# Stage semaphores cleared by four engines, and a block of memsets moved, in a three-layer graph network

## What was changed

The clears of the set are dealt in turn to SP, ACT, DVE and PE, a quarter each, inside the same block. At the head of `aggregate` the block of memsets is now built for sage alone and holds only the two memsets of DVE there; the memset of `carry` in it is gone (the one at the end of each round stays). The zeros of `er_x` are written once, by DVE in sage's last block, behind a wait for the stores that read the buffer.

```diff
--- before.py
+++ after.py
@@ -118,8 +118,23 @@
             with nc.Block() as block:
                 @block.sync
                 def _(sp):
-                    for handle in shared:
+                    for handle in shared[0::4]:
                         sp.sem_clear(handle)
+
+                @block.scalar
+                def _(act):
+                    for handle in shared[1::4]:
+                        act.sem_clear(handle)
+
+                @block.vector
+                def _(dve):
+                    for handle in shared[2::4]:
+                        dve.sem_clear(handle)
+
+                @block.tensor
+                def _(pe):
+                    for handle in shared[3::4]:
+                        pe.sem_clear(handle)
 
         def dram(name, shape, dt=F32):
             return nc.dram_tensor(name, shape, dt, kind="Internal").ap()
@@ -731,18 +746,12 @@
                           "node_xin", "node_xout", "node_hout", "node_zout"):
                     sm(n)
 
-            with nc.Block() as block:
-                @block.vector
-                def _(dve):
-                    if not gat:
+            if not gat:
+                with nc.Block() as block:
+                    @block.vector
+                    def _(dve):
                         nc.vector.memset(slots[:, :, :, D:D + 1], 1.0)
                         nc.vector.memset(node_z[:, :, :], 1.0)
-                    else:
-                        nc.vector.memset(er_x[:, :], 0.0)
-
-                @block.gpsimd
-                def _(pool):
-                    pool.memset(carry[:, :], NEG)
 
             def slot(c):
                 return c % SLOTS
@@ -1834,6 +1843,8 @@
                         means(dve, 0, ends_at, True)
                         x1_norm(dve, 0)
                         z_tails(dve, 0, ends_at)
+                        dve.wait_ge(s["node_hout"], 16 * PAIRS)
+                        nc.vector.memset(er_x[:, :], 0.0)
 
                     @block.tensor
                     def _(pe):
```

## What the kernel has to compute

```python
h = jnp.maximum(_layernorm(x), 0.0)
h_neigh = segment_sum(h[src], dst) / jnp.maximum(deg, 1.0)[:, None]
x = x + h @ W_self.T + b_self + h_neigh @ W_neigh.T         # sage
h = jnp.maximum(_layernorm(x), 0.0)
for (W, al, ar, b) in layers:                                # gat0, gat1, 4 heads of 64
    z = (h @ W).reshape(n, 4, 64)
    e = leaky_relu((z * al).sum(-1)[src] + (z * ar).sum(-1)[dst], 0.2)
    alpha = segment_softmax(e, dst)
    h = elu(segment_sum(z[src] * alpha[:, :, None], dst) + h + b)
x = x + h
```

## The kernel as it stood

| | before |
|---|---|
| time, median of 3 runs (lowest to highest) | 6322.94 us (6319.76 to 6326.38) |
| profiled execution: its time, its span | 6324.62 us, 6322.7 us |
| mean granted TensorE clock, share of full | 0.912 |
| busy PE / DVE / ACT / POOL, share of the span | 78% / 67% / 61% / 72% |
| DMA, mean over the span | 155 GB/s |

### One profiled run, no edit

The page is one execution under the profiler, slowest core; times in us unless marked ns, Lnnn a source line. Parts: engine busy times, 40 slices in busy tenths (PEclk is TensorE's granted clock), DMA queues, the critical chain, the costliest instruction groups (busy, mean ns, idle before and its releaser), DMA issues. The chain is left out here.

```text
span 6322.7 us, 118952 instructions
## 1 busy us (share of the span) xinstructions
PE 4939.9 (78%) x24993; PEld 3842.2 (61%) x24993; DVE 4257.8 (67%) x12483; ACT 3876.2 (61%) x10738; POOL 4534.3 (72%) x4715
## 2 busy tenths in 40 slices
PE   1677777777777688888888888867888888888886
PEld 0566656666656466666666666655666666666664
DVE  6344444444444378888888877857888888888887
ACT  4555555555555367777777777746666666666664
POOL 0777777777777477777777777747777777777774
PEclk9888888888888799999999999988999999999998
DMA  7566666666666355555555555535555555555553
GB/s 220 167 176 177 178 177 175 177 177 178 177 177 176 117 138 149 150 149 150 149 149 147 150 150 148 146 98 138 148 148 145 147 148 148 144 149 148 146 147 110
DMA packets 656656, 978.53 MB, mean 155 GB/s; under 512 B 174315, under 2 KB 505706, under 8 KB 655756
## 3 DMA queue, kind: packets, MB, share of 16 engines
q0 software_dynamic: 225072, 627.70, 38.0%
q1 hardware_dynamic: 431270, 347.99, 17.6%
HBM read 786.14 MB, written 189.07 MB: 154 GB/s over the span
## 5 line engine op out<-in xcount | busy, mean ns | idle before, releaser
L1156 POOL DMA_INDIRECT slots<-z_tab,rec x3126 | 3034.7, 971 | 960.9 <-issue 950.6
L1329 PE MATMUL pair<-slots,onehot 128*128 128x260 f32 (+1 forms) x9408 | 2681.5, 428 | 606.7 <-DMA slots<-h_tab,rec 560.3
L1329 PEld LDWEIGHTS pair<-slots,onehot 128*128 128x128 f32 x9408 | 1855.2, 209 | 1004.8 <-issue 735.2
L1189 ACT ACTIVATE onehot<-lanes,rec 128x128 f32<-128x128 f32 x4704 | 1496.2, 390 | 1364.0 <-PE pair L1329 1351.6
L1156 POOL DMA_INDIRECT slots<-h_tab,rec x1563 | 1495.8, 957 | 479.6 <-issue 472.3
L1513 DVE SCALAR_TENSOR_TENSOR acc<-pair,rec,acc 128x260 f32 (+1 forms) x2352 | 1030.5, 478 | 677.3 <-PE pair L1329 639.1
L1620 DVE TENSOR_TENSOR slots<-slots,ps_w 128x1040 f32<-128x1040 f32 x784 | 941.5, 1222 | 104.2 <-PE ps_w L1406 91.7
L1377 PE MATMUL ps_x<-w_self_neigh,er_x 128*64 128x128 f32 x6272 | 847.5, 285 | 84.0 <-ACT w_self_neigh L1201 84.0
L1192 ACT ACTIVATE onehot<-onehot,one_c 128x512 f32<-128x512 f32 x1176 | 848.6, 722 | 38.2
L1377 PEld LDWEIGHTS ps_x<-w_self_neigh,er_x 128*64 128x64 f32 x6272 | 702.5, 142 | 204.2 <-ACT w_self_neigh L1201 157.2
L1362 PE MATMUL ps_d<-ident,onehot 128*128 128x128 f32 x1568 | 263.4, 295 | 158.5 <-ACT onehot L1192 158.2
(11 more groups left out here) (224 smaller groups left out, 5558.8 us busy)
## 6 DMA issues: line engine op xcount, KB each, us to landing
z_tab<-node_z SPq DMA_DIRECT2D x396, 132.0 KB
node_in<-hin_tab SPq DMA_DIRECT2D x398, 128.0 KB
slots<-z_tab,rec POOLq DMA_INDIRECT x3126
node_lhs<-x_tab SPq DMA_DIRECT2D x200, 128.0 KB
out<-wz SPq DMA_DIRECT2D x199, 128.0 KB
node_in<-x_tab SPq DMA_DIRECT2D x198, 128.0 KB
x_tab<-node_in SPq DMA_DIRECT2D x198, 128.0 KB
hin_tab<-er_x SPq DMA_DIRECT2D x198, 128.0 KB
```

Of the source, the lines that this page charges most:

```text
L1156: pool.indirect_dma_start(slots[:, k, t, 0:width], None, table, bass.IndirectOffsetOnAxis(ap=rec[:, c, t:t + 1], axis=0),).then_inc(s["row ...
L1189: nc.scalar.activation(onehot[:, b, t, :], lanes[:, :], ACT.Abs, bias=rec_f[:, c, col:col + 1]).then_inc(s["wz0"], 1)
L1329: last = T.matmul(banks[(QUADS * c + q) % BANKS][:, 0:cols_in], onehot[:, b, t, :], slots[:, k, q * QT + t, 0:cols_in], start=(t == 0), st ...
```

## Timing with the edit

About level: a run takes 0.31% less time than it did.

| | before | after |
|---|---|---|
| time, median of 10 runs (lowest to highest) | 6322.18 us (6317.78 to 6328.47) | 6302.39 us (6295.6 to 6312.8) |
| ratio to the kernel before, 95% interval | | 0.9969 (0.9960 to 0.9979) |
| span of the profiled execution | 6322.7 us | 6298.3 us |

The account below looks back on a forecast made before the run. The joints, where every engine waits at a barrier until SP has cleared the set alone, were taken to lie on the path that sets the end. Clears 14.5 us plus memsets 2 us net gave 16.5 us saved: 6306.5 us, range 6300 to 6313.

Parts of the forecast that it names:

- Its mechanism at the joints: At the joints between stages every engine waits at a barrier while SP clears the whole set alone, on the ending path.
- its sum for them, 16.5 us: Whole forecast saving at the joints: likeliest 14.5 us from the clears plus 2 us net from the memsets, 0.26%.
- The price of a clear on PE: In the dealt clears at the joints, PE may be last of four engines at about 91 ns a clear.
- 4.7 to 7.5: Time left in the six clearing stretches: 4.7 us at 57 ns a clear, 7.5 us if PE takes about 91 ns.
- 14.5 was called likeliest: Saving from dealing the clears in the six stretches: 11 to 17 us, likeliest 14.5.
- 21.4 us: Six clearing stretches before the change, summed as 1.9 + 2 x 2.6 + 2 x 3.9 + 6.5 us.
- The unexplained 2.6 us: In the last clear, some 2.6 us of 6.5 that the count of 69 does not explain; may stay or go.
- The feared stalls of 2.6 us: Stalls in all three new instruction streams at each of six clears: 47 us against 17 saved, about 6353 us.
- 2 forecast: Memsets before two attention layers: 1.2 us saved twice, 0.4 us given back in sage's last block, 2 us net.
- Inside the three long loops nothing is altered: The change acts only at the joints between stages; the three long loops give no saving.

## Looking back

### Why the time fell, and which step of the prediction missed

The prediction of 6306.5 us (6300 to 6313) holds the measured 6302.4. Its mechanism at the joints is right and its sum for them, 16.5 us, a little too large, since one price in it was too low; what it put at nothing, the kernel outside the joints, gave something too. With the 14.4 us of the joints alone the time would have been 6307.8 us, inside the range as well.

**The joints are the main cause, 14.4 of 19.8 us.** Six times every engine waited at a barrier while SP cleared 35 to 69 semaphores alone. Measured from the first engine's close of the block to the last one's, these stretches fell from 22.4 us to 10.5. With the clears dealt to four engines and nothing else changed the stretches fell by the same 11.9 us and the kernel took 6304.4 us; with the memsets moved alone they stayed at 22.3 us and the kernel took 6325.9; the kernel before, timed beside both, took 6320.9. The closest pair has a quarter of the clears on ACT and the moved memsets in both kernels (DVE and PE clear in the second alone): where SP still cleared the whole set besides, the stretches took 22.3 us and the kernel 6313.9, and in the changed kernel they took 10.5 and the kernel 6302.4, 11.5 us less for 11.8 us of joints (the intervals of the two ratios touch).

**The price of a clear on PE was set too low.** For the share of the clears given to PE the prediction read 51 ns of a barrier instruction on PE against 17 on SP, and added the difference to SP's 57 ns a clear: 91 ns. The trace of the changed kernel shows 119 ns on PE, 88 on DVE, 69 on ACT and 59 on SP. So the six stretches last 10.5 us where the forecast put 4.7 to 7.5, and the clears gave 11.9 us where 14.5 was called likeliest. That PE would be last was right. The stretches before were slightly longer than the count made them, too: 22.4 us against 21.4, as the end of gat0's stage took 4.5 us where 3.9 was taken for it. With SP and ACT alone, half of the clears each, the stretches sum to 11.5 us and the kernel takes 6304.3: PE's and DVE's quarters bring almost nothing that ACT does not.

**The unexplained 2.6 us did go.** The prediction left open whether the extra time in the last clear would stay. It was a hole of 2.5 us in SP's stream of clears, from 6302.4 to 6304.9 us, with one packet of the instruction queue in it; in the three other kernels in which SP cleared all 69 the last stretch was long too, 6.5 to 6.8 us. With 18 clears on SP instead of 69 it lasts 2.2 us. The feared stalls of 2.6 us in the new streams did not appear at the clears: the six stretches are 1.1, 1.5, 1.4, 2.1, 2.2 and 2.2 us, as the counts and prices say. The Trainium skill, in "Runtime: NRT & Kernel Launch", section "Instruction fetch mechanics", says that a sequencer fetches its own instructions in blocks through a DMA queue of its own, and that this is mostly hidden. If the hole is such a fetch, the trace differs here: 2.5 us in a plain run of clears were not hidden.

**The memsets gave at the joints what was forecast, but no gain alone.** The first load of an attention layer goes out 0.3 us behind the last engine's close of the clears instead of 1.76, twice, which is 2.9 us, and the one memset that came back costs 0.4 us in sage's last block: 2.5 net against 2 forecast. With the memsets moved and nothing else changed, however, the kernel took 6325.9 us against 6320.9, a ratio of 1.0007 (0.9998 to 1.0016), so these 2.5 us are seen in the stretches and not in the time; what took them back there is open.

**"Inside the three long loops nothing is altered" was wrong.** Where SP kept all its clears and ACT, DVE and PE merely cleared a quarter too, in SP's shadow, no joint was shorter and the kernel still took 6314.1 us against 6320.9 before, a ratio of 0.9988 (0.9979 to 0.9997). ACT's stream is enough for this: adding ACT's clears alone to the kernel with the memsets moved brought it from 6325.9 to 6313.9 us at equal joints, by intervals that just do not meet (0.9998 to 1.0016 and 0.9978 to 0.9996), and taking them from the changed kernel raised it from 6302.4 to 6309.2, though there the intervals overlap. What is altered in the loops for certain is the fetching of instructions: in all three kernels whose ACT clears nothing, gat0's loop of some 2 ms moved 165 or 166 packets of instructions, 10 in each full pass through its body, and in the five others 92 to 95, 5 in a pass. So instructions added to ACT ahead of the loop make the loop itself fetch less.

That this is where the time comes from is not shown. In one trace of each kernel gat0's loop took 2030.8 to 2035.0 us with the many packets and 2024.9 to 2029.9 with the few, but with ACT's quarter given to SP most passes with 10 packets took 121.0 to 121.1 us, as long as passes with 5 where SP and ACT halved the clears, and three passes at a lower granted clock made most of the difference between these two loops. The same section of the Trainium skill says that a taken branch to a target outside the small window that the sequencer holds forces a fetch before execution can go on, and it would let such a loop depend on where its body lies. The traces fit that as far as ACT goes on 0.4 us behind its branch in the passes with 10 packets and 0.2 us in those with 5; no trace here shows addresses, and that the added clears shift ACT's loop against the blocks in which it is fetched is argued. The size is uncertain too: 5 us in the changed kernel, which its interval of 13 to 25 us does not tell from none, and 12 us in the pair with equal joints.

### What to carry to other kernels

Price a joint between stages by the last engine to close its block, and deal serial bookkeeping by each engine's own price: here SP and ACT with halves did within 2 us what four engines with quarters did. When a kernel with long loops moves by a few tenths of a per cent, add the same instructions where they cost nothing at the joint before crediting the edit: here a quarter of the clears on ACT moved a kernel by 12 us at equal joints, as much as the joints themselves. The instruction packets, compared loop by loop, tell that a stream now lies differently; whether they cost time has to be read pass by pass, beside the granted clock.

### What the runs showed that was not expected

- One semaphore clear costs, from start to start, about 57 to 59 ns on SP, 69 on ACT, 88 on DVE and 119 on PE, although the instruction itself lasts 28 to 56 ns.
- A plain run of 69 clears on SP can stop for 2.5 us in the middle, with an instruction packet in the hole; the last joint was long in all four kernels in which SP cleared the whole set.
- A quarter of the clears on ACT ahead of a loop of some 2 ms takes the loop's instruction packets from 165 to 94, from 10 to 5 in a pass, and yet passes of 121.0 to 121.1 us were seen with either number.
